# Layer norms of a transformer's middle block taken one sequence at a time, and row scaling moved from VectorE to ScalarE

## What was changed

- Before attention: `entry_norms` computes the norms of sequences 0 to 6 (28 columns) with the same chain, inside the last drain step of the first loop. The residual and statistics of sequence 7 move behind step 0 of attention, and GpSimd computes its norm.
- Between attention and the MLP, and after the MLP: each sequence's moments are formed by four `bn_aggr` on VectorE right behind its statistics, and GpSimd computes the inverse roots with a power operation (`middle_norms`), sequence by sequence. Both chains of 32 columns are gone.
- The scaled rows in attention, and `first_rows` in both fills, are written by ScalarE (`scaled_rows`, one activation for each tile), no longer by VectorE. That of the second loop's sequence 0 comes in step 6 of the MLP, and so its shifting DMAs can start then.
- The two loops of the middle are unrolled.

```diff
@@ helpers
+        def entry_norms(dve):
+            most = ALL - TILES
...
+            dve.wait_ge(astat, STATS0 + most)
+            ln_chain(dve, achain, CHAIN0, st, m, v, ra, tmpA, 1e-5)
...
+            nc.vector.scalar_tensor_tensor(shiftA[:, 0:most], m, -1.0, ra, ALU.mult, ALU.mult).then_inc(shiftA_set, 1)
...
+            dve.sem_inc(norms[0], SEQS - 1)
+        def aggregate(dve, j, count):
+            dve.wait_ge(astat, count)
             for n in range(TILES):
+                nc.vector.bn_aggr(mvA[:, j * TILES + n, :], statsA[:, j * TILES + n, :]).then_inc(moments, 1)
+        def scaled_rows(act, j, done):
+            for n in range(TILES):
+                nc.scalar.activation(tile_of(Y, j, n), tile_of(X, j, n), ACT.Identity, bias=col_of(shiftA, j, n),
+                                     scale=col_of(rstdA, j, n)).then_inc(done, 1)
@@ attention_steps, mlp_steps
-            with eng.Fori(1, SEQS - 1) as j:
+            for j in range(1, SEQS - 1):
-            with eng.Fori(1, SEQS // 2 - 1) as m:
+            for m in range(1, SEQS // 2 - 1):
@@ middle, TensorE
+                    if j == 0:
+                        pe.wait_ge(ff_evac, UNITS + 1)
@@ middle, ScalarE
                     nc.scalar.copy(qpT, ps[:, 4, :]).then_inc(eqT, 1)
+                    act.wait_ge(norms[0], j + 1)
+                    scaled_rows(act, j, ay)
...
+                if k == SEQS - 2:
+                    act.wait_ge(norms[2], 1)
+                    scaled_rows(act, 0, a_ln)
+                    act.wait_ge(a_ln, TILES * (SEQS + 1))
+                    act.sem_inc(y_final, 1)
@@ middle, VectorE
-                    rows(X, j, rstdA, lambda n: tile_of(Y, j, n), ay)
                 if prev:
                     dve.wait_ge(aadd, j)
                     row_stats(Y, j - 1)
+                    aggregate(dve, j - 1, STATS0 + ALL + TILES * j)
+                if j == 0:
+                    residuals(dve, 0, SEQS - 1, SEQS)
+                    aggregate(dve, SEQS - 1, STATS0 + ALL)
...
                 row_stats(X, k)
+                aggregate(dve, k, STATS0 + 2 * ALL + TILES * (k + 1))
...
-            dve.wait_ge(astat, STATS0 + ALL)
-            ln_chain(dve, achain, CHAIN0, st, m, v, ra, d, 1e-5)
...
-            dve.wait_ge(astat, STATS0 + 2 * ALL)
-            ln_chain(dve, achain, c + 1, st, m, v, ra, d, 1e-6)
...
-            dve.wait_ge(astat, STATS0 + 3 * ALL)
-            ln_chain(dve, achain, c + 1 + CHAIN, st, m, v, ra, d, 1e-5)
@@ loops, ScalarE (the same rows are taken out of VectorE's others, after_first and start of loop 2)
+                    if f == 0 and isinstance(i, int) and i == 1:
+                        for j in range(3 + s, 4 + s if s < 3 else SEQS):
+                            first_rows(0, j)
+                    elif f == 1 and isinstance(i, int) and i < 2 and TILES * i + s + 1 < SEQS:
+                        first_rows(1, TILES * i + s + 1)
+            def first_rows(f, j):
+                act.wait_ge(*((shiftA_set, 1) if f == 0 else (norms[2], j + 1)))
+                scaled_rows(act, j, a_ln)
+                act.wait_ge(a_ln, TILES * (SEQS * f + j + 1))
+                act.sem_inc(y_final, 1)
@@ loops, VectorE
                     if s == 0 and drain == 1:
-                        residuals(f, 4, SEQS - 1)
+                        residuals(dve, f, 4, SEQS - 1)
+                        if f == 0:
+                            entry_norms(dve)
@@ GpSimd
+            def middle_norms():
+                for kind, seqs in ((0, range(SEQS - 1, SEQS)), (1, range(SEQS)), (2, range(SEQS))):
+                    for j in seqs:
...
+                        pool.wait_ge(moments, TILES * ((0 if kind == 0 else SEQS * (kind - 1) + j + 1) + 1))
+                        k = step(v, mvA[:, cols4, 1], (epsilon, tiny, epsilon)[kind][:, :], ALU.add)
+                        k = step(ra, v, minus_half[:, :], ALU.pow, k)
...
+                        pool.sem_inc(norms[kind], 1)
```

More of the change, by code:

```diff
@@ L47 @@
 FIRST, TABLES, HIDDEN, LATE = 2, 2, 2, 3
-ZEROS, SETS = 8, 3 + 7 * DEPTH
+ZEROS, SETS = 9, 3 + 7 * DEPTH
 EARLY_SETS = 3 + 6
@@ L213, in build @@
         rstdA = sb("rstdA", [P, SEQS * TILES])
+        shiftA = sb("shiftA", [P, SEQS * TILES])
         rstdB = sb("rstdB", [P, SEQS * TILES])
         tmpA = sb("tmpA", [P, 3, SEQS * TILES])
+        mvA = sb("mvA", [P, SEQS * TILES, 2])
+        tiny = sb("tiny", [P, TILES])
         aden = sb("aden", [P, TILES, AH])
@@ L251, in build @@
         b2_added, w2_ready, ff_evac = sem("b2_added"), sem("w2_ready"), sem("ff_evac")
-        a_ln = sem("a_ln")
+        a_ln, shiftA_set = sem("a_ln"), sem("shiftA_set")
+        moments, pool_norm = sem("moments"), sem("pool_norm")
+        norms = [sem(f"norms{n}") for n in range(3)]
         ax1, astat, achain, an1, ay, aqk, abd, aden_done, aatt, aadd, an2, aout, ares, afin = (
@@ L342, in row_stats, with rows @@
                 nc.vector.bn_stats(col_of(statsA, j, n).rearrange("p a s -> p (a s)"), tile_of(src, j, n)).then_inc(astat, 1)
-        def rows(src, j, rstd, dst, done):
+        ALL = SEQS * TILES
+        def entry_norms(dve):
+            most = ALL - TILES
+            st, m, v, ra, rb = statsA[:, 0:most, :], meanA[:, 0:most], varA[:, 0:most], rstdA[:, 0:most], rstdB[:, 0:most]
+            d = [tmpA[:, n, 0:most] for n in range(3)]
+            dve.wait_ge(astat, STATS0 + most)
+            ln_chain(dve, achain, CHAIN0, st, m, v, ra, tmpA, 1e-5)
+            c = CHAIN0 + CHAIN
+            dve.wait_ge(achain, c)
+            nc.vector.tensor_tensor(d[0], ra, ra, ALU.mult).then_inc(achain, 1)
+            dve.wait_ge(achain, c + 1)
+            nc.vector.tensor_tensor(d[0], d[0], v, ALU.mult).then_inc(achain, 1)
+            dve.wait_ge(achain, c + 2)
+            nc.vector.tensor_scalar(d[1], d[0], 1e-6, None, ALU.add).then_inc(achain, 1)
+            for k in range(RSQRT_OPS):
+                rsqrt_op(nc, dve, achain, c + 3, k, d[1], d[0], rb, d[2])
+            c += 3 + RSQRT_OPS
+            dve.wait_ge(achain, c)
+            nc.vector.tensor_tensor(rb, rb, ra, ALU.mult).then_inc(achain, 1)
+            nc.vector.scalar_tensor_tensor(shiftA[:, 0:most], m, -1.0, ra, ALU.mult, ALU.mult).then_inc(shiftA_set, 1)
+            dve.wait_ge(achain, c + 1)
+            dve.wait_ge(shiftA_set, 2)
+            dve.sem_inc(norms[0], SEQS - 1)
+        def aggregate(dve, j, count):
+            dve.wait_ge(astat, count)
             for n in range(TILES):
-                nc.vector.tensor_scalar(dst(n), tile_of(src, j, n), col_of(meanA, j, n), col_of(rstd, j, n),
+                nc.vector.bn_aggr(mvA[:, j * TILES + n, :], statsA[:, j * TILES + n, :]).then_inc(moments, 1)
+        def rows(src, j, mean, rstd, dst, done):
+            for n in range(TILES):
+                nc.vector.tensor_scalar(dst(n), tile_of(src, j, n), mean(n), col_of(rstd, j, n),
                                         ALU.subtract, ALU.mult).then_inc(done, 1)
@@ L485, in middle_act, with shifts, residuals @@
             nc.scalar.preload_act_table_set("natural_log_exp_and_others")
+        def shifts(lo):
+            nc.vector.scalar_tensor_tensor(shiftA[:, lo:], meanA[:, lo:], -1.0, rstdA[:, lo:], ALU.mult, ALU.mult).then_inc(shiftA_set, 1)
+        def scaled_rows(act, j, done):
+            for n in range(TILES):
+                nc.scalar.activation(tile_of(Y, j, n), tile_of(X, j, n), ACT.Identity, bias=col_of(shiftA, j, n),
+                                     scale=col_of(rstdA, j, n)).then_inc(done, 1)
+        def residuals(dve, f, a, b):
+            done = (ax1, out_ready)[f]
+            dve.wait_ge(y_final, y_base(f) + SEQS + SEQS + b)
+            for j in range(a, b):
+                nc.vector.scalar_tensor_tensor(X4[:, bass.ds(j, 1), :].rearrange("p a n -> p (a n)"),
+                                               Y4[:, bass.ds(j, 1), :].rearrange("p a n -> p (a n)"), 0.5,
+                                               X4[:, bass.ds(j, 1), :].rearrange("p a n -> p (a n)"),
+                                               ALU.mult, ALU.add).then_inc(done, 1)
+            if f == 0:
+                for j in range(a, b):
+                    dve.wait_ge(ax1, j + 1)
+                    row_stats(X, j)
         def middle_dve(dve):
@@ L490, in attention_in @@
             def attention_in(j):
-                rows(X, j, rstdB, lambda n: nA[:, n, :], an1)
+                dve.wait_ge(norms[0], j + 1)
+                mean = (lambda n: col_of(meanA, j, n)) if j < SEQS - 1 else (lambda n: mvA[:, j * TILES + n, 0:1])
+                rows(X, j, mean, rstdB, lambda n: nA[:, n, :], an1)
             def attention(j, cur, nxt, prev):
@@ L527, in attention @@
                     row_stats(Y, j - 1)
+                    aggregate(dve, j - 1, STATS0 + ALL + TILES * j)
+                if j == 0:
+                    residuals(dve, 0, SEQS - 1, SEQS)
+                    aggregate(dve, SEQS - 1, STATS0 + ALL)
             def mlp_in(k):
```

(62 more changed lines are left out.)

## The computation

```python
x = x + 0.5 * ffn(layernorm(x, 1e-5))      # 2 layers x 8 sequences = 16 units
x = x + attn(layernorm(x, 1e-5))           # the middle
x = x + 0.5 * ffn(layernorm(x, 1e-5))      # again 16 units

def attn(y):
    ln1 = layer_norm(y, gamma, beta)       # eps 1e-6, a norm of a normed row
    ...                                    # q, k, v; linear attention; wo
    add1 = attn_out + y
    h = gelu(layer_norm(add1, gamma, beta) @ w1 + b1)
    return gelu(h @ w2 + b2) + add1
```

## Where the time went without the edit

| | |
|---|---|
| median of 3 runs | 1605.23 us (1603.79 to 1606.14) |
| profiled execution | 1605.38 us, span 1603.5 us |
| busy: PE, DVE, ACT, POOL | 89%, 72%, 70%, 60% of the span |
| mean granted TensorE clock | 0.959 |
| 720 to 760 us (start of the middle): PE, DVE, ACT, POOL busy | 25.05, 20.12, 7.51, 1.26 of 40 us; clock 0.78 |
| 760 to 800 us (attention): the same | 35.45, 31.20, 11.71, 0.00; clock 1.00 |
| 840 to 880 us (MLP): the same | 40.00, 19.39, 20.22, 0.00; clock 1.00 |
| 880 to 920 us (into the second loop): the same | 19.42, 25.86, 10.00, 8.53; clock 0.72 |
| 920 to 960 us (its fill): the same | 29.14, 35.62, 23.88, 19.62; clock 0.85 |
| 960 to 1000 us: the same | 32.37, 33.97, 27.25, 25.12; clock 0.96 |
| VectorE's wait for TensorE before 723.16 us, in the first loop's last step | 6.24 us |

### Profiler output for the unedited kernel

How to read it: one execution, slowest core, us unless ns; L and a number is a source line. 1 busy time by engine, 2 the same in 40 slices (tenths; PEclk the granted TensorE clock), 3 DMA queues, 4 the chain that set the end, 5 groups by cost and what they waited for, 6 DMA issues and landing times.

```text
span 1603.5 us, 43441 instructions
## 1 busy us (share of the span) xinstructions
PE 1421.4 (89%) x15128; PEld 1100.3 (69%) x15128; DVE 1151.1 (72%) x2384; ACT 1130.5 (70%) x3498; POOL 955.6 (60%) x838
## 2 busy tenths in 40 slices
PE   3679999999999999976879578999999999999996
PEld 2567777777777777754847356777777777777773
DVE  6897777777777777755744698777777777777762
ACT  2558888888888888841234266888888888888872
POOL 3556777777777777740000256777777777777762
PEclk8789999999999999988989789999999999999998
DMA  5110111111111111110000111111111111111111
GB/s 207 24 43 21 45 45 45 44 44 43 45 45 45 45 45 45 40 38 1 0 1 0 29 25 47 46 45 45 45 45 45 45 45 45 45 45 43 37 33 68
DMA packets 94277, 67.46 MB, mean 42 GB/s; under 512 B 73232, under 2 KB 73360, under 8 KB 94096
## 3 DMA queue, kind: packets, MB, share of 16 engines
q1 hardware_dynamic: 93018, 66.47, 16.1%
q10 hardware_dynamic: 1206, 0.29, 0.1%
HBM read 7.34 MB, written 2.10 MB: 6 GB/s over the span
## 4 chain that ended last, share of the span: by engine, by line
PE 35%; DVE 8%; ACT 8%; issue 4%; POOL 1%; DMA 0%; SPq 0%; DVEq 0%; POOLq 0%; ACTq 0%
PE ps L698 6%; PE ps L686 6%; ACT pr L929 5%; PE ps L712 3%; PE ps L723 3%; PE ps L778 3%; PE ps L705 3%; PE ps L835 2%; PE ps L431 2%; PE ps L440 2%; PE ps L808 2%; DVE nmax L1104 2%; DVE Y L347 1%; DVE ss L1098 1%; PE ps L383 1%
## 5 line engine op out<-in xcount | busy, mean ns | idle before, releaser
L1278 POOL TENSOR_TENSOR rot<-t,rot 128x512 f32<-128x512 f32 x256 | 327.6, 1280 | 186.8 <-DVE rot L1065 186.8
L1287 POOL TENSOR_TENSOR rot<-rot,rn 128x1024 f32<-128x1024 f32 x128 | 244.6, 1911 | 289.1 <-DVE rn L1084 282.4
L929 ACT ACTIVATE pr<-ps,nmax 128x128 f32<-128x128 f32 x1024 | 361.7, 378 | 75.4 <-DVE nmax L1104 75.4
L1305 POOL TENSOR_TENSOR pr<-pr,rs 128x512 f32<-128x512 f32 x256 | 261.9, 1044 | 87.0 <-DVE rs L1149 87.0
L1062 DVE TENSOR_TENSOR t<-ps,ropeL 128x512 f32<-128x512 f32 x256 | 175.4, 685 | 78.6 <-ACT sq L936 72.3
L698 PE MATMUL ps<-wqkv_hi,hT_hi 128*128 (+1 forms) x384 | 201.4, 524 | 26.5 <-DVE rot L1065 15.1
L929 ACT ACTIVATION_READ_ACCUMULATOR pr<-ps,nmax 128x1 f32 x1024 | 222.5, 217 | 0.0
L686 PE MATMUL ps<-h2T,w 128*128 128x512 f32 (+1 forms) x384 | 203.7, 632 | 7.2 <-ACT h2T L972 6.6
L1104 DVE TENSOR_REDUCE nmax<-ps 128x8 f32<-128x1024 f32 x128 | 156.3, 1221 | 40.3 <-PE ps L778 36.6
L835 PE MATMUL ps<-pT,Vm 128*64 128x64 f32 x2048 | 138.4, 233 | 47.0 <-DVE pT L1089 43.1
L1065 DVE TENSOR_TENSOR rot<-ps,ropeL 128x512 f32<-128x512 f32 x256 | 174.3, 681 | 0.0
(11 more groups left out here) (150 smaller groups left out, 2865.2 us busy)
## 6 DMA issues: line engine op xcount, KB each, us to landing
Vm<-Vs SPq DMA_DIRECT2D x224, 128.0 KB, 2.4
w<-w1all SPq DMA_DIRECT2D x32, 341.0 KB, 2.6
yst<-Y SPq DMA_DIRECT2D x32, 128.0 KB
h<-Y SPq DMA_DIRECT2D x30, 128.0 KB
yst<-Y SPq DMA_DIRECT2D x32, 112.0 KB
h<-Y SPq DMA_DIRECT2D x32, 112.0 KB
out<-X SPq DMA_DIRECT2D x8, 256.0 KB, 2.1
Y<-in_wqkv SPq DMA_DIRECT2D x2, 768.0 KB, 7.9
```

Source lines behind the costliest of these rows:

```text
L929: e = nc.scalar.activation(pr[:, ts % 2, b, :], bS[h][:, pair * P:(pair + 1) * P], ACT.Exp, bias=nmax[:, 4 * h + pair:4 * h + pair + 1], a ...
L1278: nc.gpsimd.tensor_tensor(rot[:, s, n, :], t1[:, n, :, :].rearrange("p h d -> p (h d)"), rot[:, s, n, :], ALU.add).then_inc(added[n], 1)
L1287: nc.gpsimd.tensor_tensor(both, both, rn[:, tn // 2, (tn % 2) * 2 * HEADS:(tn % 2 + 1) * 2 * HEADS] .unsqueeze(2).to_broadcast([P, 2 * HEA ...
L1305: nc.gpsimd.tensor_tensor(p4, p4, rs[:, 4 * b:4 * b + 4].unsqueeze(2).to_broadcast([P, 4, P]), ALU.mult).then_inc(pn_done, 1)
```

## Timing with the edit

New time over old: 0.969, so faster.

The changed kernel took 1554.51 us (median of four runs, 1553.85 to 1559.42) against 1605.53 us before: a ratio of 0.969, 95% interval 0.967 to 0.971, or 51 us less. Its first profiled execution was the slowest of the four, 1559.42 us. The same kernel in a second series had a median of 1554.52 us, and its profiled execution took 1554.80 us. That second profile is compared here, save where the text names the first.

What follows compares the result with a forecast made beforehand. Where the change acts, TensorE was taken to stand idle for want of VectorE. Gains of 11.7 + 3 + 10.9 + 20 + 2, about 48 us, gave 1557 us, range 1545 to 1571.

Steps and rivals of the forecast that it cites:

- Before attention: First loop's end to attention: norm chain fits VectorE's 6.24 us wait, overrunning harmlessly by about 1 us; gain 11.7 us.
- Between attention and the MLP: From the end of attention's statistics to the MLP's rows: an aggregation of about 0.5 us replaces the chain; gain 3 us.
- Before the second loop: MLP's end to second loop: rows and DMAs done during the MLP; gelu, table load, copy, subtraction remain; gain 10.9 us.
- The fills: First units of both loops: 13 row groups go to ScalarE, gaining 1 to 3 us each, about 20 us together.
- Inside attention: Attention and MLP: chain runs through TensorE and ScalarE, so moving rows off VectorE, more aggregations and unrolling give nothing.
- The clock: TensorE at both starts: shorter idle stretches leave its clock higher; gain 2 us.
- The other side: ScalarE's 13 groups enter the chain without releasing VectorE, +25 us, eating the middle's 26; with code fetching 1609 us; slower 0.02.
- The sum: Whole kernel: gains of 11.7 + 3 + 10.9 + 20 + 2, about 48 us.

## Review

### Why the prediction was right, and where it was off

The main cause of the 51 us: TensorE no longer waits, at four places, for things that stood in a line on VectorE or behind it. About 29 us come from the last steps of the first loop and the middle, where the times from the last product or sum to the next product, before attention, before the MLP and before the second loop, shrank from 13.7, 8.3 and 15.2 us to 1.5, 5.05 and 4.0 us; about 18 us come from the first units of both loops (the pipeline fills), where the scaled rows left VectorE. Undoing single parts gave their price back: the norm chain behind the loop again, +13.3 us; the second loop's first rows and DMAs after the MLP again, +10.1 us; the fills' rows on VectorE again, +20.0 us; attention's rows on VectorE with the loops rolled again, +4.1 us. With the 3.25 us between attention and MLP, read from the trace alone, these come to 50.8 us. That this is so near to 51 is partly luck: the norm chain behind the loop cost more when put back than its removal had gained, and 3.4 us of the norm chain after the MLP were never put back.

**Before attention.** Forecast: the chain of small operations, moved into VectorE's 6.24 us wait in the loop's last step, overruns it by a harmless 1 us, and attention starts 11.7 us earlier. Right: the trace shows 12.2 us. The chain took 6.8 us there, and VectorE still had to wait 0.21 us for TensorE behind it, so there was no overrun.

**Between attention and the MLP.** Forecast: 3 us, as an aggregation takes the chain's place. Right: 3.25 us. Three of the aggregations take 0.28 us in the chain. GpSimd's roots for one sequence take about 1.3 us (0.20 us for the addition, 1.01 us for the power), and they run while the next sequence is in attention.

**Before the second loop.** Forecast: 10.9 us, since rows and shifting DMAs are done during the MLP. Right: 11.2 us in the trace. The path was partly another: the forecast let the gelu, the table load, the copy and the subtraction remain, while in the chain VectorE's residual, statistics and aggregations (861.41 to 863.42 us) stand between gelu and subtraction. They end with ScalarE's table load and copy (863.28), so the length came out alike. Writing the rows after the MLP again shows what stood there: 1.66 us of rows, three DMA issues, 2.42 us of transfer and 1.13 us of transposes in a line.

**The fills.** Forecast: 1 to 3 us for each of 13 groups of four tiles, 20 us together. Right: with the rows on VectorE again the kernel took 20.0 us more, and before and changed differ by 18.4 us there (7.8 and 10.6). Rows cost VectorE 3.45 to 4.89 us for four tiles beside GpSimd, against 1.1 us where GpSimd is idle, and cost ScalarE 1.55 us, where 1.9 were forecast. Only the difference was won: ScalarE's rows stand between its exponentials and the square that VectorE waits for, 2.58 us at a time. The Trainium skill, page "SBUF — State Buffer", section "SBUF: two separate sides", says that VectorE and GpSimd share a port pair as an exclusive lock: of a VectorE operation in a mode that uses two ports and a GpSimd operation, the one that starts first holds the pair for its whole instruction. The traces agree: an operation on 24 columns took 3.45 us beside one of GpSimd that took 3.42 us, and all 38 row tiles that took more than 0.4 us in the kernel before ended within 0.1 us of a GpSimd operation.

**Inside attention.** Forecast: nothing, as VectorE has slack in the period. This step failed, by little. The period is indeed 8.11 us in every variant, but the first and the last step are no steady state: there VectorE's rows, statistics and the division stand in the chain one behind the other. Moving attention's rows back and rolling the loops cost 4.1 us, of which 1.65 us are seen between attention's first product and its last sum. Between the kernel before and the changed one that stretch shrank by 2.25 us; 1.6 us of it are the warmer first products, and only 0.65 us is left for the rows and the loops.

**The clock.** Forecast: 2 us for both starts together. At attention's start it was 1.6 us: the first group of products took 3.56 us before and 1.97 us now. The term leaves out the fills: the same products kept TensorE busy 5.7 and 6.2 us less in them, at a granted clock of 0.91 and 0.97 in place of 0.85 and 0.88 (2.0 and 4.4 us less in the slowest execution, 1559.42 us). What part of this lay in the chain is not separated; it is inside the 18.4 us of the fills, for which the forecast gave another reason alone, the shorter rows. A colder start also costs more than was thought. With the norm chain back behind the loop TensorE did 1.12 us of work in 8 us, and then ran at a granted clock of 0.50 and 0.54 for 6.4 us, which cost 3.0 us in three groups of matmuls; in the changed kernel the clock there was 1.00. So the idle time cost more than itself, and putting the norm chain back, expected at 6.4 us, cost 13.3 us. The levels are 1.2 and 2.4 GHz. The Trainium skill, page "TensorE: Matmul & The Clock Gate", Part 1, says that an idle array is clocked at half rate; the 0.50 after the idle stretch agrees. In the trace the stretch around the middle is 12.1 us longer: 6.7 us of idle time, 1.2 in the loop's last step, 3.0 in those three groups, 1.2 later. The last microsecond of the 13.3 is not located.

**The other side.** The forecast feared that ScalarE's rows would enter the chain without releasing VectorE's time, for 1609 us. They did enter the chain, at about 1.55 us a group, but they replaced twice as much. Its own terms, 26 us gained and 25 lost, come to about 1604 us; the other 5 us were left to the fetching of unrolled code, and no run shows such a cost.

**The sum.** It was 3 us short. By the traces the three waits gave 1.0 us more than forecast, the fills 1.6 us less, the clock at attention's start 0.4 us less than the 2 us for both starts. Attention gave 0.65 us, the first loop's last steps 0.5 us and the second loop beyond its fill 2.7 us, and for these three nothing was forecast. The nearness of the total is thus partly small errors that cancel, and the largest part of the 3 us has no known cause.

**Open.** These 2.7 us lie where the code is the same. Units there took 40.5 to 40.8 us in the one trace of the kernel before and 40.5 us in the changed kernel. With the fills' rows on VectorE again the changed kernel took 581.2 us there, against 582.65 and the 585.39 of the kernel before, so the 2.7 us don't come from those rows; what they come from wasn't tried. Nor was it tried what rolling the loops does alone.

### What to carry to other kernels

Read a stage's first and last steps apart from its period: an engine with slack in the period can still be in the chain at both ends, and there the chains of small operations and the DMAs that feed the next stage cost their full length, and TensorE's clock on top. Look for the idle time of the same engine a little earlier (here 6.24 us) and put such a chain there, and do it by piece where the pieces come one by one. When an engine's operation takes several times as long in one stage as in another, look at its neighbour's timeline before its own: here the rows that lasted as long as GpSimd's operations were cheap on ScalarE.

### What the runs showed of the hardware that was not expected

- A VectorE operation on SBUF can last as long as the GpSimd operation beside it, whatever its own size: 24 columns took 3.45 us. The row statistics (bn_stats) and operations that read PSUM kept their time. In the kernel before 120 bn_stats on 128 columns in the loops ran beside GpSimd and took 0.27 to 0.30 us, as did the 8 others, and 208 products of PSUM with the rotation table took 0.67 to 0.69 us, as did the 48 others.
- Taking and writing the 128 numbers of a row with a step of two didn't change this: 297/1080/1927 ns against 296/1078/1927 ns.
- TensorE's idle time can cost more than itself: 8 us with 1.12 us of work were followed by 6.4 us at a granted clock of 0.50 and 0.54, for 3.0 us more.
- The same kernel's profiled executions differed by 4.6 us (1559.42 and 1554.80 us), spread over the stretches in which TensorE has gaps; the steady units took 40.5 us in both.
